# The state of a delta-rule layer, per head instead of per pair of heads

**Profiler page.** One profiled execution on the slowest core, in us unless ns is written; L12 is line 12 of the kernel. 1 busy time (PEld: TensorE's weight loads), 2 busy tenths in 40 slices (PEclk: granted clock), 3 DMA queues, 4 the chain that ended last, 5 costly groups with the idle time before them and its releaser, 6 DMA issues. The chain is left out here.

```text
span 1835.4 us, 36093 instructions
## 1 busy us (share of the span) xinstructions
PE 1699.9 (93%) x12392; PEld 1326.0 (72%) x12392; DVE 1105.1 (60%) x2233; ACT 646.6 (35%) x1369; POOL 409.9 (22%) x650
## 2 busy tenths in 40 slices
PE   4699999999999976899999999999689999999998
PEld 4587787877787756677787778777466777777775
DVE  5677677877777634677777777777434323331333
ACT  4344454444544324344434443443231111111110
POOL 2243343443333322222212221222100000000000
PEclk8899999999999988899999999999789999999999
DMA  5012121121121107345354535453061011101100
GB/s 160 20 35 50 43 54 41 43 65 41 42 54 30 44 25 225 88 122 139 98 132 121 138 98 132 122 137 81 35 226 46 1 46 46 46 0 46 46 23 23
DMA packets 164442, 136.08 MB, mean 74 GB/s; under 512 B 64576, under 2 KB 134400, under 8 KB 164352
## 3 DMA queue, kind: packets, MB, share of 16 engines
q1 hardware_dynamic: 164352, 135.02, 27.0%
HBM read 56.78 MB, written 27.33 MB: 46 GB/s over the span
## 5 line engine op out<-in xcount | busy, mean ns | idle before, releaser
L2027 DVE TENSOR_SCALAR f_hq<-f_bank,f_b 128x512 fp8e4<-128x512 f32 x64 | 48.0, 751 | 279.5 <-PE f_bank L94 279.5
L92 PE MATMUL f_bank<-f_xt_hi,f_w 128*128 128x512 f32 x512 | 204.1, 399 | 1.7 <-DVE f_xt_lo L2018 1.7
L93 PE MATMUL f_bank<-f_xt_lo,f_w 128*128 128x512 f32 x512 | 203.7, 398 | 0.0
L94 PE MATMUL f_bank<-f_xt_hi,f_w 128*128 128x512 f32 x512 | 202.9, 396 | 0.0
L1645 DVE TENSOR_REDUCE c_mx<-c_bank 128x2 f32<-128x512 f32 x256 | 165.2, 686 | 35.1 <-PE c_bank L1395 35.1
L1981 ACT ACTIVATE f_hq<-f_bank,f_b 128x512 fp8e4<-128x512 f32 x64 | 44.0, 687 | 359.5 <-PE f_bank L94 359.5
L1560 ACT ACTIVATE c_pt<-c_bank 128x512 f32<-128x512 f32 x256 | 132.2, 614 | 90.2 <-PE c_bank L1412 90.2
L1660 DVE RECIPROCAL c_rec<-c_bank 128x256 f32<-128x256 f32 x64 | 112.5, 1758 | 54.1 <-PE c_bank L1428 52.4
L92 PEld LDWEIGHTS f_bank<-f_xt_hi,f_w 128*128 128x128 f32 x512 | 96.7, 189 | 26.5 <-issue 2.1
L2093 POOL TENSOR_SCALAR f_va<-f_mv 128x1 f32<-128x1 f32 x32 | 8.2, 258 | 476.6 <-DVE f_mv L2044 476.6
L1941 PE MATMUL f_bank<-f_w,f_hq 128*128 128x512 fp8e4 x512 | 113.0, 379 | 1.1 <-DVE f_w L2070 1.1
(11 more groups left out here) (222 smaller groups left out, 4165.3 us busy)
## 6 DMA issues: line engine op xcount, KB each, us to landing
c_kst<-c_k_hi SPq DMA_DIRECT2D x128, 128.0 KB, 2.3
c_qst<-c_q_hi SPq DMA_DIRECT2D x128, 128.0 KB, 3.4
d_xt<-in_xt SPq DMA_DIRECT2D x16, 518.0 KB, 3.7
d_xn<-in_x SPq DMA_DIRECT2D x16, 512.0 KB, 3.9
x_scratch<-d_x SPq DMA_DIRECT2D x16, 512.0 KB, 3.7
c_xr<-x_scratch SPq DMA_DIRECT2D x16, 512.0 KB, 5.4
c_kst<-c_k_lo SPq DMA_DIRECT2D x64, 128.0 KB, 2.3
c_qst<-c_q_lo SPq DMA_DIRECT2D x64, 128.0 KB, 3.3
```

The lines of the kernel that those rows point to most:

```text
L92: pe.matmul(out, lhi, rhi, start=first, stop=False)
L93: pe.matmul(out, lhi, rlo, start=False, stop=False)
L94: return pe.matmul(out, llo, rhi, start=False, stop=last)
L2027: dve.tensor_scalar(hq[:, m, :], bank[m % 4][:, :], b1[:, m:m + 1], 0.0, ALU.add, ALU.max, saturate=False)\
```

**Starting point.**

| what | value |
|---|---|
| time, median of 3 runs | 1840.36 us (1838.08 to 1842.65) |
| the profiled execution's own time | 1837.18 us |
| span of its trace | 1835.4 us |
| granted TensorE clock, mean | 0.97 |
| TensorE busy, whole span | 1699.9 us (93%) |
| VectorE busy, whole span | 1105.1 us (60%) |
| TensorE busy between 300 and 400 us | 97.70 us of 100, clock 1.00 |
| VectorE busy between 300 and 400 us | 77.08 us of 100 |
| `state`, first and last start | 78.4 and 663.7 us |
| `copy_state` (L895), median of 16 | 692 ns |
| `rest_of_v` (L901), median of 16 | 688 ns |

**Task.**

```python
def step(S, xs):
    qc, kc, vc, bc = xs
    kb = kc * bc[:, None]
    A = jnp.tril(kb @ kc.T, -1)
    U = solve_triangular(eye + A, vc * bc[:, None] - kb @ S, lower=True)
    o = qc @ S + jnp.tril(qc @ kc.T) @ U
    return (S + kc.T @ U, o)
```

**Change tried.**

`state` makes one product per head instead of one per pair: 64 keys by 128 values, written to the partitions 0 to 63 for the even heads and 64 to 127 for the odd ones (two column groups of the array), into the first 256 columns of bank 5. The unwanted cross blocks are no longer computed. `copy_state` is two plain copies, one for each half of the partitions; the mask and its load go away, and `s` is set to zero once at the start. `key_state` makes one product per head from 64 rows (two row groups), the even heads into bank 6, the odd ones into bank 5. `rest_of_v` becomes two subtractions, one for each bank. The second product with the state, in `output_second`, stays as it was.

```diff
-        own_head = sb("own_head", [P, 2 * DV])
...
-        s_s = sig("s", 1)
+        s_s = sig("s", 2)
...
-        SMALL = 6
+        SMALL = 5
...
+        def own(hh):
+            return slice((hh // 2) * DV, (hh // 2 + 1) * DV)
...
-            sp.dma_start(own_head[:, :], io["own_head"]).then_inc(small_in, 16)
...
             def state(b, par):
                 after(pe, us, b, 1)
                 after(pe, merge_cp, b, CP_Y3 + 1)
-                for pr in range(PAIRS):
-                    o = slice(pr * 2 * DV, (pr + 1) * 2 * DV)
-                    last = pe.matmul(bank[5][:, o], kq[:, par, 0, pr * P:(pr + 1) * P], u[:, 0, o], start=True, stop=True)
+                for hh in range(H1):
+                    last = pe.matmul(bank[5][side(hh % 2), own(hh)], kq[:, par, 0, hh * DK:(hh + 1) * DK],
+                                     u[:, 0, hh * DV:(hh + 1) * DV], start=True, stop=True)
                 last.then_inc(tail.sem, 1)
 
             def key_state(b, par):
                 after(pe, s_s, b)
                 after(pe, kqts, b, NC)
-                for pr in range(PAIRS):
-                    o = slice(pr * 2 * DV, (pr + 1) * 2 * DV)
-                    last = pe.matmul(bank[6][:, o], kqt[:, par, 1, pr * 256:pr * 256 + P], s[:, o], start=True, stop=True)
+                for hh in range(H1):
+                    pr, r = hh // 2, side(hh % 2)
+                    last = pe.matmul(bank[6 - hh % 2][:, own(hh)], kqt[r, par, 1, pr * 256:pr * 256 + P], s[r, hh * DV:(hh + 1) * DV],
+                                     start=True, stop=True)
                 last.then_inc(tail.sem, 1)
...
-            act.wait_ge(zeros, 4)
+            act.wait_ge(zeros, 5)
...
             def copy_state(b):
                 after(dve, tail, b, 2)
                 after(dve, tail, b, 6, 1)
-                dve.tensor_tensor(s[:, :].rearrange("p (g n) -> p g n", g=PAIRS), bank[5][:, :].rearrange("p (g n) -> p g n", g=PAIRS),
-                                  bcast(own_head[:, :].unsqueeze(1), [P, PAIRS, 2 * DV]), ALU.mult).then_inc(s_s.sem, 1)
+                of_pair = s[:, :].rearrange("p (g j n) -> p g j n", j=2, n=DV)
+                for j in range(2):
+                    r = side(j)
+                    dve.tensor_copy(of_pair[r, :, j], bank[5][r, 0:PAIRS * DV].rearrange("p (g n) -> p g n", g=PAIRS)).then_inc(s_s.sem, 1)
 
             def rest_of_v(b, par):
                 after(dve, tail, b, 3)
                 after(dve, vc, b, 2)
-                dve.tensor_tensor(v[:, par, 1, :], v[:, par, 1, :], bank[6][:, :], ALU.subtract).then_inc(w1d.sem, 1)
+                of_head = v[:, par, 1, :].rearrange("p (g j n) -> p j g n", j=2, n=DV)
+                for j in range(2):
+                    last = dve.tensor_tensor(of_head[:, j], of_head[:, j], bank[6 - j][:, 0:PAIRS * DV].rearrange("p (g n) -> p g n", g=PAIRS),
+                                             ALU.subtract)
+                last.then_inc(w1d.sem, 1)
...
-            pool.wait_ge(zeros, 4)
+            pool.memset(s[:, :], 0.0).then_inc(zeros, 1)
+            pool.wait_ge(zeros, 5)
```

More of the change, by code:

```diff
@@ L2119, in constants @@
     return {"ident": np.eye(P, dtype=np.float32), "causal": (i <= j).astype(np.float32), "consts": consts,
-            "own_head": (i // DK == np.arange(2 * DV)[None] // DV).astype(np.float32),
             "neg_eye": np.broadcast_to(-np.eye(SB, dtype=np.float32), (BLOCKS, SB, SB)), "ones": np.ones((P, DH), np.float32)}
```

**Predicted.** The prediction took TensorE to set the pace in the first layer: 0.66 us saved per element, 10.6 us in sixteen, half lost waiting for VectorE, leaving 5.3 us and 1835.0 us, 8 times in 10 between 1827 and 1842 us.

**After the run.** Change in run time: +0.27%.

The changed kernel takes 1845.26 us (median of 18 runs, 1841.81 to 1851.31), the kernel before 1840.46 us in as many runs: a ratio of 1.0027, with an interval of 1.0018 to 1.0036. It is 4.8 us slower.

The account below looks back on a forecast made before the run.

Parts of the forecast that it names:

- the saving on TensorE: First layer, state and key products: 0.33 us saved twice, 0.66 us per batch element, 10.6 us in sixteen.
- the growth of VectorE's copy of the state: VectorE's copy between the two products, split in two instructions: about 0.03 us longer.
- Both products become 0.33 us shorter: State and key products on TensorE: each section falls to about 0.53 us, at the Gram product's ratio of 0.62.
- VectorE's copy and subtraction each grow by about 0.03 us: Copy after the state product, subtraction after the key product: two instructions take 0.72 us where one takes 0.69.
- Half of TensorE's gain is lost in the wait for VectorE: At the state's copy and the subtraction: half of the 10.6 us counted as lost, 5.3 us remain.
- The way to the other side: Both sections: 64-wide halves do not overlap, weight loads cost, VectorE's 0.06 us lands on the path; 4 us slower, 1844.5 us.

Follow-up runs that it names:

- TensorE's part alone: The changed kernel with one masked copy and one subtraction over both banks, so only TensorE's products stay split: 1838.13 us, 0.9988 of the kernel before.

**Why the prediction was wrong.**

The forecast was 1835.0 us in a range of 1827 to 1842; the kernel took 1845.26 us, slower than before by 4.8 us. That stays within 0.3%, an outcome to which the forecast gave 0.45, but its range and its direction missed. Two terms of its sum were mis-sized: the saving on TensorE, 0.66 us per element, which was 0.10, and the growth of VectorE's copy of the state, 0.03 us, which was 0.30.

The main cause is the two plain copies. Each reads one half of PSUM's partitions, and they do not overlap each other or the instruction behind them: the pair holds VectorE for 0.91 us where the one masked copy held it for 0.61. This lies between the state product and the product that needs the corrected values, and TensorE has to wait for it there. With the masked copy put back alone, and both products still split, the kernel took 1838.62 us, 0.9992 of the time before (0.9982 to 1.0003): the whole loss came back. In 13 elements that was 6.15 us. Of these, 4.1 lay in the waits before the key product and before the product that needs the corrected values; 2.8 lay in transposes that wait for a copy of ScalarE, and by which way VectorE's turn lengthens that wait was not found; other parts took 0.8 more.

Step by step:

- *Both products become 0.33 us shorter, by the ratio of the Gram product (the keys with themselves, eight passes in two row groups).* The products themselves nearly did: the state product's own stretch fell from 0.86 to 0.58 us, the key product's from 0.86 to 0.65 where it had no wait. The step failed because a stretch that ends with the product's last pass leaves out what the next product pays. At the change of the array's shape the load before stands idle for 0.36 us and the one behind for 0.17 us. Measured up to the third pass behind, `state` saved 0.08 us and `key_state` 0.02. The Gram product, taken as the model, stands behind another product of special shape and was measured to its own end only, so its row could not show the price to the neighbours. With TensorE's part alone the kernel was 2 us faster, not 10.6.
- *VectorE's copy and subtraction each grow by about 0.03 us, since two instructions over 256 elements take 0.72 us where one over 512 takes 0.69.* For the subtractions it was 0.06, measured by how long they hold the engine (0.67 for 0.61). For the copies it was 0.30, ten times as much. The row that this came from is a pair over all 128 partitions, whose instructions overlap; a pair on two different halves does not. Written as a multiplication by 1, the half copies held VectorE for the same 0.91 us; over all 128 partitions the pair held it for 0.79, though each instruction lasted 53 ns longer, and the kernel took 1842.35 us. The Trainium skill, VectorE: DVE Perf Modes, section "Two Vector instructions with no wait between them", has a model for it: an instruction whose input from PSUM, or whose output into SBUF, starts in another group of 32 partitions than the last such one starts only when everything before it has finished. The traces agree: 0.45 us held for 0.42 us of copying, against 0.40 for 0.475 without the change of partitions. The copies change both input and output at once, so which of the two it takes is not shown.
- *Half of TensorE's gain is lost in the wait for VectorE.* That VectorE is nearly on the path was right, and it was the point that should have weighed most: what is saved on TensorE in front of such a wait comes back only in part, and what is added to the other engine can cost more than itself (the copies' 0.30 us in each of 13 elements, 3.9 us, cost 6.15). In the 13 steady elements the product behind the subtraction took 4.49 us more, and the transposes that wait for a late copy of ScalarE 2.69 us more; the two products and what follows them gave back 2.95.
- *The way to the other side: halves that do not overlap, VectorE's 0.06 us on the path, 1844.5 us.* The time was nearly this one, but by luck, from other terms: TensorE's halves did overlap, and VectorE's were the ones that did not.

What stays open is the size of VectorE's part by itself. With TensorE's products as before and only the copies and subtractions split, the kernel took 1852.02 us. In 13 elements that is 10.9 us, of which 0.36 us per element explain 4.7. 2.5 us were found in the waits before the key product and the product behind it, and 5.0 in the transposes that wait for ScalarE's late copy. About 3.3 lay in work during and around two stretches of 3.4 us in which TensorE's granted clock was 0.50, each behind 2.5 us without work. The copy of ScalarE starts 0.02 us after the signal of the product that it reads; why that signal comes up to 3.1 us after the recorded end of the product is not known. Nor do the two parts add up: in 13 elements the split of TensorE's products alone gave back 2.2 us, that of VectorE's instructions alone cost 10.9, both together cost 4.2.

**What to carry to other kernels.**

Count a split instruction by how long it holds its engine until the next one starts, and take that from a row that also changes partitions, not from a row that merely has the same number of elements. Count a change of the array's shape up to the second or third product behind it, since its price is paid there. And where another engine's turn stands between two products that TensorE is about to wait for, do not buy TensorE's time with that engine's.

**What the runs showed of the hardware.**

Two VectorE instructions of 256 elements held the engine for 0.67 us (subtractions, all 128 partitions), 0.79 us (multiplications by a column, all 128) or 0.91 us (copies or multiplications by 1, partitions 0 to 63 and then 64 to 127). A copy on half of the partitions was no shorter than a subtraction on all: 422 ns over 64 partitions and 256 elements, 418 over 128 partitions and 256 elements. The split in column groups cut the passes of `state` from 0.86 to 0.58 us and the section with its neighbours from 1.56 to 1.48. Twice, in the kernel with VectorE's part alone, TensorE stood without work for 2.5 us, and its granted clock then fell from 1.00 to 0.50 for 3.4 us.
